# Attention cores with 8-column heads: products in row halves, masked maxima on VectorE, two column parts for the probability product

**Trace summary.** The page is one execution under the profiler, slowest core; times in us unless marked ns, Lnnn a source line. Parts: engine busy times, 40 slices in busy tenths (PEclk is TensorE's granted clock), DMA queues, the critical chain, the costliest instruction groups (busy, mean ns, idle before and its releaser), DMA issues. The chain is left out here.

```text
span 2419.5 us, 31456 instructions
## 1 busy us (share of the span) xinstructions
PE 1896.1 (78%) x8382; PEld 934.8 (39%) x8458; DVE 1774.8 (73%) x3305; ACT 1016.7 (42%) x1969; POOL 883.1 (36%) x835
## 2 busy tenths in 40 slices
PE   4989988989383798569996983898755888839997
PEld 2433333433162343422223441444621233337775
DVE  4788888787646775368883485874367999879998
ACT  1334333334232466025774101565145666525553
POOL 3567666666302133120001013232102666634443
PEclk8899999999686899679998897999685988859998
DMA  2000000000002652153430005541002000020000
GB/s 86 3 5 5 3 5 5 3 5 3 27 1 83 124 86 45 55 147 58 71 57 2 0 1 158 90 82 34 4 16 53 0 0 0 0 88 1 0 0 18
DMA packets 104886, 86.17 MB, mean 36 GB/s; under 512 B 20978, under 2 KB 99316, under 8 KB 104148
## 3 DMA queue, kind: packets, MB, share of 16 engines
q1 hardware_dynamic: 104788, 85.02, 15.8%
HBM read 46.71 MB, written 19.92 MB: 28 GB/s over the span
## 5 line engine op out<-in xcount | busy, mean ns | idle before, releaser
L503 PE MATMUL bank<-stg_kM_st,stg_q_st 128*128 128x512 bf16 (+3 forms) x726 | 240.1, 340 | 67.6 <-PEq L265 53.0
L2168 ACT ACTIVATE l0a_core_probs<-bank 128x512 f32<-128x512 f32 x256 | 152.1, 598 | 326.4 <-PE bank L2081 320.6
L521 PE MATMUL bank<-stg_q_st,stg_kE_st 128*128 128x512 bf16 (+3 forms) x748 | 236.6, 332 | 20.3 <-ACT l1f_core_probs L584 6.1
L1483 POOL TENSOR_TENSOR l3scan_hc<-l3scan_state,l3scan_c_sb 128x512 f32<-128x512 f32 x128 | 162.2, 1270 | 81.9 <-DVE l3scan_state L1465 74.2
L555 DVE TENSOR_REDUCE l1f_core_rowmax<-bank 128x1 f32<-128x512 f32 x256 | 158.8, 679 | 36.6 <-PE bank L503 27.5
L2008 DVE TENSOR_REDUCE l0a_core_rowmax<-bank 128x1 f32<-128x512 f32 x256 | 168.8, 664 | 18.9 <-PE bank L1988 17.2
L1423 PE MATMUL bank<-l3scan_hc,ident 128*128 128x512 f32 x256 | 152.9, 688 | 30.2 <-DVE l3m_zs L1475 21.0
L584 ACT ACTIVATE l1f_core_probs<-bank 128x512 f32<-128x512 f32 x256 | 139.3, 598 | 80.9 <-PE bank L521 77.1
L2198 POOL TENSOR_TENSOR l0a_core_total<-l0a_core_total,l0a_core_probs 128x1024 f32<-128x1024 f32 x64 | 155.0, 2422 | 8.6 <-ACT l0a_core_probs L2168 1.6
L1988 PE MATMUL bank<-l0a_core_k_hi,l0a_core_q_split 128*128 128x512 f32 x256 | 150.4, 595 | 9.2 <-DVE l0a_core_rowmax L2008 5.4
L1465 DVE TENSOR_TENSOR_SCAN l3scan_state<-l3scan_decay,bank 128x512 f32<-128x512 f32 x128 | 153.9, 1208 | 1.5 <-ACT l3scan_decay L1445 1.5
(11 more groups left out here) (503 smaller groups left out, 4354.1 us busy)
## 6 DMA issues: line engine op xcount, KB each, us to landing
l3g_w<-in_l3f_w SPq DMA_DIRECT2D x18, 256.0 KB, 5.9
stg_v_st<-l1a_v_v_pad SPq DMA_DIRECT2D x16, 256.0 KB, 5.1
stg_v_st<-l1f_v_v_pad SPq DMA_DIRECT2D x16, 256.0 KB, 5.1
stg_v_st<-l2a_v_v_pad SPq DMA_DIRECT2D x16, 256.0 KB, 4.9
stg_q_st<-l1a_q_scr SPq DMA_DIRECT2D x16, 192.0 KB, 3.4
stg_kM_st<-l1a_k_scr SPq DMA_DIRECT2D x16, 192.0 KB, 4.3
stg_kE_st<-l1a_k_scr SPq DMA_DIRECT2D x16, 192.0 KB, 4.9
stg_q_st<-l1f_q_scr SPq DMA_DIRECT2D x16, 192.0 KB, 3.4
```

Of the source, the lines that this page charges most:

```text
L503: mm = nc.tensor.matmul(out[:, 0:keys_to(qt)], q_st[g][:, h, qt * P:(qt + 1) * P], kM_st[g][:, h, 0:keys_to(qt)], start=True, stop=not causal)
L521: nc.tensor.matmul(e_bank[s % E_BANKS][:, q_from(kt):SEQ], kE_st[g][:, h, kt * P:(kt + 1) * P], q_st[g][:, h, q_from(kt):SEQ], start=True, ...
L1483: nc.gpsimd.tensor_tensor(hc[n % HC_RING][:, :], state[n % RING][:, :], c_sb[n % RING][:, :], ALU.mult).then_inc(hc_done, 1)
L2168: nc.scalar.activation(probs[p % 2][:, kt, h, :], e_bank[(p + s + (s >= SUM_AT)) % 2][:, :], ACT.Exp, scale=scale).then_inc(exp_done, 1)
```

**Timings so far.**

| what | value |
| --- | --- |
| median of the runs | 2423.06 us |
| the profiled execution's own time | 2421.45 us |
| its span in the trace | 2419.5 us |
| granted TensorE clock over the span | 0.874 of full speed |
| TensorE busy | 1896.1 us (78%) |
| VectorE busy | 1774.8 us (73%) |
| ScalarE busy | 1016.7 us (42%) |
| exponentials of l1a, first to last | 811.0 to 963.7 us |
| exponentials of l1f, first to last | 1097.8 to 1296.8 us |
| exponentials of l2a, first to last | 1526.9 to 1680.6 us |

**Task.**

```python
q, k, v = heads(x @ Wq), heads(x @ Wk), heads(x @ Wv)        # (4, 16, 512, 8)
logits = jnp.einsum('bhqd,bhkd->bhqk', q, k) / sqrt(8)
logits = logits + (1.0 - tril) * -1e10                        # l1a and l2a only
attn = jax.nn.softmax(logits, axis=-1)
out = jnp.einsum('bhqk,bhkd->bhqd', attn, v)
out = merge_heads(out) @ Wo
```

**Change tried.** Each staged tile keeps two heads in rows 0 to 63 and two in rows 64 to 127 (48 rows of terms and the two rows of maxima from row 48 of each half), and successive products alternate between the halves. Maxima and scores use the same k tile; v is read where it lies and no longer copied to a staging tile. The mask product is gone: in the causal layers VectorE adds the mask and takes the maximum in one TENSOR_TENSOR_REDUCE, which writes its sums back to PSUM. Maxima go 28 steps ahead of the scores rather than 32, the bank use is 4 for maxima and 3 for scores in the steady part and 7 in the lead-in, and the maxima are turned right after the last one of a unit. The product with v comes in two column parts for all key tiles of l1f and for the first two of the causal layers. Two kinds of products whose results nobody reads are added: four 128x512 fp32 ones ahead of the first score, and one of 384 columns before each causal transpose. Loops over sequences are unrolled.

```diff
+def load_group(eng, b, g, qk_scr, staging, staged):
+    q_st, k_st = staging
+    tokens = slice(b * SEQ, (b + 1) * SEQ)
+    q_rows, k_rows = (scr.rearrange("j (d h) t -> (j d) h t", h=HEADS) for scr in qk_scr)
+    for r in range(2):
+        heads, rows = slice(GROUP * g + 2 * r, GROUP * g + 2 * r + 2), slice(HALF_ROWS * r, HALF_ROWS * r + TERM_ROWS)
+        eng.dma_start(q_st[g][rows, :, :], q_rows[:, heads, tokens]).then_inc(staged[g], 16)
+        eng.dma_start(k_st[g][rows, :, :], k_rows[:, heads, tokens]).then_inc(staged[g], 16)
...
+                nc.vector.memset(mask[:, 0:SEQ - P], 0.0)
+                nc.vector.tensor_copy(mask[:, SEQ - P:SEQ], w["mask"][:, :])
...
-    q_st = [st.sb(f"q_st{s}", [P, GROUP, SEQ], BF16) for s in range(SLOTS)]
-    kM_st = [st.sb(f"kM_st{s}", [P, GROUP, SEQ], BF16) for s in range(SLOTS)]
-    kE_st = [st.sb(f"kE_st{s}", [P, GROUP, SEQ], BF16) for s in range(SLOTS)]
-    v_st = [st.sb(f"v_st{s}", [P, TPS, GROUP, 32]) for s in range(SLOTS)]
...
+    q_st, k_st = ([st.sb(f"{n}{s}", [P, 2, SEQ], BF16) for s in range(SLOTS)] for n in ("q_st", "k_st"))
...
-    E_BANKS, M_BANKS = (4, 2) if causal else (2, 4)
...
+    AHEAD = STEPS + 3 * STEPS // 4
...
-        mm = nc.tensor.matmul(out[:, 0:keys_to(qt)], q_st[g][:, h, qt * P:(qt + 1) * P], kM_st[g][:, h, 0:keys_to(qt)],
-                              start=True, stop=not causal)
...
+    def half(r):
+        return slice(HALF_ROWS * r, HALF_ROWS * r + TERM_ROWS)
+    def with_max(r):
+        return slice(HALF_ROWS * r, HALF_ROWS * (r + 1))
+    def m_step(n):
+        i, s = divmod(n, STEPS)
+        qt, j, r = TPS - 1 - s // GROUP, s % GROUP // 2, s % 2
+        return i, s, qt, j, r, 2 * TPS * r + TPS * j + qt
+    def e_step(n):
+        i, s = divmod(n, STEPS)
+        kt, j, r = s // GROUP, s % GROUP // 2, s % 2
+        return i, s, kt, j, r, 2 * r + j
+    M_LAST = STEPS * UNITS
+    bank_of, before = {}, {}
+    def give_banks():
+        held = {}
+        def give(key, banks, n):
+            bank = banks[n % len(banks)]
+            bank_of[key], before[key] = env.bank[bank], held.get(bank)
+            held[bank] = key
+        every, maxima, scores = (0, 1, 2, 3, 4, 5, 6), (0, 1, 2, 3), (4, 5, 6)
+        for n in range(STEPS):
+            give(("m", n), every, n)
+        give(("t", 0), every, STEPS)
+        for n in range(STEPS, AHEAD):
+            give(("m", n), every, n + 1)
+        used = 0
+        for n in range(0, M_LAST, 2):
+            for k in range(2):
+                give(("e", n + k), scores, n + k)
+            if turns_at(n):
+                give(("t", turns_at(n)), maxima, used)
+                used += 1
+            for k in range(2):
+                if n + k + AHEAD < M_LAST:
+                    give(("m", n + k + AHEAD), maxima, used)
+                    used += 1
+    def turns_at(n):
+        i, s = divmod(n + AHEAD - 2, STEPS)
+        return i - 1 if s == 0 and i <= UNITS else 0
...
+    def pe_m(pe, n):
+        i, s, qt, j, r, _ = m_step(n)
+        g = i % GROUPS
         if s == 0:
...
+            pe.wait_ge(staged[g], 64 * (i // GROUPS + 1))
+        wait_bank(pe, ("m", n))
+        nc.tensor.matmul(bank_of["m", n][:, 0:keys_to(qt)], q_st[g][half(r), j, qt * P:(qt + 1) * P], k_st[g][half(r), j, 0:keys_to(qt)],
+                         start=True, stop=True).then_inc(m_ready, 1)
+    def pe_t(pe, i):
+        pe.wait_ge(max_done, STEPS * (i + 1))
+        wait_bank(pe, ("t", i))
         if causal:
...
+            nc.tensor.matmul(bank_of["t", i][:, P:SEQ], env.ident[:, :], env.xT[:, P:SEQ], start=True, stop=True)
+        nc.tensor.transpose(bank_of["t", i][0:STEPS, 0:P], rowmax[i % 2][:, :], env.ident[:, :]).then_inc(turned, 1)
+    def pe_e(pe, n):
+        i, s, kt, j, r, _ = e_step(n)
+        g = i % GROUPS
         if s == 0:
...
+            pe.wait_ge(m_rows[g], 32 * M_PARTS * (i // GROUPS + 1))
+        wait_bank(pe, ("e", n))
+        nc.tensor.matmul(bank_of["e", n][:, q_from(kt):SEQ], k_st[g][with_max(r), j, kt * P:(kt + 1) * P],
+                         q_st[g][with_max(r), j, q_from(kt):SEQ], start=True, stop=True).then_inc(e_ready, 1)
+    def pe_v(pe, i, kt, part):
+        b, g = divmod(i, GROUPS)
+        whole = causal and kt >= 2
+        if whole and part:
+            return
+        if part == 0:
+            if causal:
+                pe.wait_ge(masked, TPS * i + kt + 1)
+            else:
+                pe.wait_ge(exp_done, STEPS * i + GROUP * (kt + 1))
+            if kt == 0 and i:
+                pe.wait_ge(o_kept, i)
+        middle = (q_from(kt) + SEQ) // 2
+        cols = slice(q_from(kt), SEQ) if whole else (slice(q_from(kt), middle), slice(middle, SEQ))[part]
+        for h in range(GROUP):
+            mm = nc.tensor.matmul(o_bank[32 * h:32 * (h + 1), cols], v_pad[:, TPS * b + kt, GROUP * g + h, :],
+                                  probs[:, kt, h, cols], start=kt == 0 and part == 0, stop=kt == TPS - 1 and (whole or part == 1))
+        if whole or part:
+            mm.then_inc(pv_done, 1)
+    def pe_keep_busy(pe):
+        for _ in range(4):
+            nc.tensor.matmul(o_bank[:, :], env.ident[:, :], env.xT[:, 0:SEQ], start=True, stop=True)
+    def dve_max(dve, n):
+        i, s, qt, j, r, col = m_step(n)
+        dve.wait_ge(m_ready, n + 1)
+        src, out = bank_of["m", n][:, 0:keys_to(qt)], rowmax[i % 2][:, col:col + 1]
         if causal:
...
+            nc.vector.tensor_tensor_reduce(out=src, in0=src, in1=mask[:, SEQ - keys_to(qt):SEQ], scale=1.0,
+                                           scalar=-3.0e38, op0=ALU.add, op1=ALU.max, accum_out=out).then_inc(max_done, 1)
         else:
...
...
+    def act_exp(act, n):
+        i, s, kt, _, _, h = e_step(n)
+        if s % GROUP == 0 and i:
+            act.wait_ge(pv_done, TPS * (i - 1) + kt + 1)
+        act.wait_ge(e_ready, n + 1)
+        nc.scalar.activation(probs[:, kt, h, q_from(kt):SEQ], bank_of["e", n][:, q_from(kt):SEQ], ACT.Exp,
+                             scale=scale).then_inc(exp_done, 1)
+        if s == GROUP and i:
+            act_keep(act, i - 1)
...
+            for n in range(STEPS):
+                pe_m(pe, n)
+            pe_t(pe, 0)
+            for n in range(STEPS, AHEAD):
+                pe_m(pe, n)
+            pe_keep_busy(pe)
+            for n in range(0, M_LAST, 2):
+                i, s, kt = e_step(n)[0:3]
+                for k in range(2):
+                    pe_e(pe, n + k)
+                if turns_at(n):
+                    pe_t(pe, turns_at(n))
+                for k in range(2):
+                    if n + k + AHEAD < M_LAST:
+                        pe_m(pe, n + k + AHEAD)
+                if s == GROUP - 2 and i:
+                    pe_v(pe, i - 1, TPS - 1, 0)
+                    pe_v(pe, i - 1, TPS - 1, 1)
+                elif s % GROUP == GROUP - 2 and kt:
+                    pe_v(pe, i, kt - 1, 0)
+                elif s % GROUP == 0 and kt >= 2:
+                    pe_v(pe, i, kt - 2, 1)
+                elif s == 0 and i:
+                    pe_v(pe, i - 1, TPS - 2, 1)
+            pe_v(pe, UNITS - 1, TPS - 2, 1)
+            pe_v(pe, UNITS - 1, TPS - 1, 0)
+            pe_v(pe, UNITS - 1, TPS - 1, 1)
...
```

More of the change, by code:

```diff
@@ L31 @@
 TERM_ROWS = len(Q_TERMS) * DH
-MAX_ROW = 64
+HALF_ROWS = 64
+MAX_ROW = TERM_ROWS
 M_PARTS = 2
@@ L225, in all_sent, with attention8_prep @@
         eng.wait_ge(sem, 16 * len(TERM_RUNS[0]) * len(range(i, units, len(sent))))
[L228 to L239, removed]
+def load_group(eng, b, g, qk_scr, staging, staged):
[6 more added lines that the diff above has]
+        eng.dma_start(k_st[g][rows, :, :], k_rows[:, heads, tokens]).then_inc(staged[g], 16)
+def attention8_prep(env, st, cfg, qk_scr, v_pad, staging, staged, part, sent, mask):
     nc, tag = env.nc, cfg["tag"]
@@ L244, in attention8_prep @@
     weights = dict(cfg["weights"])
-    if consts:
+    if mask is not None:
         weights["mask"] = "causal_mask"
@@ L280, in _ @@
                         sp.wait_ge(sent[i], 16 * len(TERM_RUNS[0]))
-                    sp.wait_ge(v_kept, 1)
                 if u > 2 and u % 2:
-                    load_group(sp, 0, u // 2 - 1, qk_scr, v_pad, staging, staged)
+                    load_group(sp, 0, u // 2 - 1, qk_scr, staging, staged)
             if not cfg["send_late"]:
@@ L433, in _, with attention8_core @@
         def _(dve):
[L434 to L439, removed]
+            for tile in k_st:
+                for r in range(2):
+                    nc.vector.memset(tile[HALF_ROWS * r + 32:HALF_ROWS * (r + 1), :, :], -1.0)
         @block.gpsimd
         def _(pool):
[L443 to L448, removed]
+            for tile in q_st:
+                for r in range(2):
+                    nc.gpsimd.memset(tile[HALF_ROWS * r + 32:HALF_ROWS * (r + 1), :, :], 0.0)
+    return q_st, k_st
+def attention8_core(env, st, cfg, qk_scr, v_pad, o_raw, staging, staged, sent, mask):
```

(177 more changed lines are left out.)

1 line of the change is left out of this document (removed).

**Outcome.** Run time went down by 2.6%.

The kernel takes 2359.67 us (median; 2357.7 to 2361.61) against 2423.52 us for the kernel before on the same chip: a ratio of 0.9739 (95% interval 0.9722 to 0.9756), 64 us less. The profiled execution has a span of 2355.8 us at a mean clock of 0.866. The ratios compare executions at the usual granted clock, since single ones, of the kernel before too, ran at a lower clock and took longer.

A forecast was written before the change was run, and what follows sets the result against it. The prediction took TensorE to bound the kernel where the change acts, with VectorE becoming the limit in l1f. Its terms, 20 + 5 - 5 = 20 us saved, gave 2403 us, 2372 to 2432 in 8 of 10 cases.

The forecast's parts named there:

- the core of the non-causal attention: l1f, first maximum to last exponential: some 190 us against 215, 25 us saved, of which 20 counted.
- the two causal ones: Causal attention cores: dearer masked reductions and transpose waits use up VectorE's idle time; 0 to 3 us lost in each.
- everything else: Over the program: smaller staging tiles, fewer copies and less clearing save an estimated 5 us.
- TensorE bounds it, and overlapping halves make VectorE the limit: Steady l1f and l1a: TensorE busy 48.3 and 46.1 of 50 us; overlapping row halves should make VectorE the limit.
- splitting and waiting at the transposes: l1f: VectorE needs about 14 us for splitting and for waiting on the 16 transposes.
- the tail: End of l1f's core: 28 exponentials at 0.54 us each, 15 us.
- The waits at the transposes: Causal layers: the wait at each transpose, with its unread product, takes about another 1 us a unit.
- The price of the masked reduction: Causal layers: 0.67 us for the masked reduction against 0.62 for the plain, 0.05 more each, 13 us a layer.
- The way to the other side: Whole kernel: no overlap or a lower clock gives about 2434 us; slower by over 0.2% had chance 0.16.
- halves that do not overlap: First condition for about 2434 us: row halves do not overlap, so l1f stays at 12.4 us a unit.
- a lower clock under a lighter TensorE: Alternative condition for about 2434 us: lighter TensorE load lowers its clock from 1.00; causal layers lose 3 to 8 us each.

**Why the prediction was wrong.**

The forecast was 2403 us (2372 to 2432); the kernel took 2359.67. The direction and the main place of the gain were right, its size was not: 20 us forecast, 64 measured. The sum was 20 us from the core of the non-causal attention, 5 lost in the two causal ones, and 5 from everything else; all three terms were too low, and the miss of 44 us has these three parts.

**Main cause of the outcome.** Of the 64 us, 42.3 are the core of the non-causal attention (l1f), from first maximum to last exponential, from 220.3 to 178.0 us. There the change replaces a loop in which TensorE and ScalarE wait for each other by one in which VectorE hardly waits (busy 49.83 of 50 us). It takes three things together. Undone one at a time in the changed kernel, they leave that core at 220.2 us (neighbouring products from the same row half, so that they don't overlap; an estimated 7 us of these come from a lower granted clock in part of that trace), 214.9 us (two banks for scores instead of three) and 192.4 us (the product with v in one piece instead of two column parts), against 178.0 with all. With the overlap kept, but two banks and one piece, the core takes 240.9 us, more than before the change, and the kernel 0.9992 of the time before. So no single one is the cause: the overlap makes room on TensorE (a pair of 512-column products in 0.39 us instead of 0.60), and the third bank and the parts let ScalarE work through TensorE's product with v. No run undoes the rest of the change in this core (maxima 28 steps ahead instead of 32, transposes directly behind the last maximum, v read where it lies, unrolled loops), so what these bring is not shown.

**"TensorE bounds it, and overlapping halves make VectorE the limit": right in the end, incomplete as a mechanism.** In the non-causal core VectorE is now busy 49.83 of 50 us, and the halves do overlap. But a TensorE busy 97% before the change wasn't only out of capacity: its order of work left ScalarE idle (0.94 us at the product with v that was looked at), and then it waited for ScalarE's banks. The prediction never named the third score bank or the column parts, and they decide whether the overlap is worth anything. The step came true through parts of the change that the forecast gave no work to do, and so by luck: by the overlap alone VectorE would not have become the limit. In the causal cores it did not become the limit alone: VectorE still sits idle 21.9 us before the maxima of the first one, waiting for TensorE's products. The Trainium skill, in "TensorE: Matmul & The Clock Gate", Part 3 on packing small matmuls, says that small products placed in different tiles of the array, as in different row groups, run concurrently; the 0.39 us for a pair in two halves against 0.60 in one half agree. "Perfetto Trace Analysis" of the Trainium skill, under Matmuls, advises to rotate independent products through different PSUM banks so that emptying one overlaps the next; the 37 us that the non-causal core loses without the third bank agree.

**First mis-sized term, the core of the non-causal attention: 22 us.** The forecast took it as 215 us before and 190 after, and then counted only 20 of the 25. Before it had 220.3 us, 5 more: its first maximum starts 21.3 us ahead of the first exponential, and I had taken the 15 to 17 us of the causal layers. After it has 178.0 us, 12 less than 190. The 256 maxima are busy 154.4 us, not 158.8, since they follow each other almost without gaps; splitting and waiting at the transposes came to about 9 us, not 14; the tail was 15 us, as reckoned; and 158.8, 14 and 15 add up to 188, which was rounded up to 190. Counting 20 instead of 25, the last 5 us of the miss, had no row behind it.

**Second, the causal cores: 11 us.** The forecast was a loss of about 5 us over both; they gained 3.9 and 2.6. The forecast's own figures leave a gain: of 34.9 us that VectorE sat idle before the maxima of a layer, 13 were to go to dearer reductions and 16 to the transposes, which leaves 6, and yet 0 to 3 us lost were counted for each, without a row. The waits at the transposes were smaller besides: VectorE waited 8.0 us at the 16 of the first layer, 0.5 us a unit and not 1. The price of the masked reduction was nearly right: with plain maxima in its place the 256 of a layer are busy 107.2 us instead of 116.8, 0.04 us each against my 0.05. What I missed is that the reductions of the kernel before, with waits between them, were busy 116.5 us, and the same plain ones in the new order only 107.2: the mask took back a saving that I hadn't counted. VectorE's idle time before the maxima of the first causal layer fell from 34.9 to 21.9 us at the same time. Against that stands a cost for which the forecast had no term: the lead-in, from the first maximum to the first exponential, grew from 15.0 to 19.5 us in one causal layer and from 15.1 to 20.1 in the other, and is 14.2 in both without the products whose results nobody reads.

**Third, everything outside the cores: 10 us.** I gave it 5 us and it came to 14.9. Clearing the staging tiles took 6.8 us less, above all because four memsets of two rows at 1.76 us each are gone. Another 5.3 us lie ahead of that, in the first layer, whose code is unchanged: the clearing starts at 736.8 us instead of 742.1. In the six traces of the changed kernel with edits it starts at 737.5 to 741.0 us, with the same code up to there, so most of these 5.3 us is no more than the spread between executions, and no run shows it to be an effect of the change. That much of the gain is luck.

**The way to the other side** named two conditions. The first, halves that do not overlap, didn't arise; when it is brought about by taking neighbouring products from the same half, the kernel still is at 0.9938 of the time before. The second, a lower clock under a lighter TensorE, is held off by the products whose results nobody reads: without them the granted clock in the first causal core is 0.91 to 0.93 instead of 1.00. It wouldn't have cost anything on balance. Without them the kernel took 2345.59 us, 14 us less than with them: the causal cores became 8.1 and 8.8 us shorter, 5.3 and 5.9 of these in the lead-in up to the first exponential, and VectorE's waits for transposes fell from 19.0 to 5.0 us over the three cores.

**What to carry to other kernels.**

When two engines hand banks to each other, look in the timeline at what the consumer does during the producer's longest piece: its idle time there, times the number of pieces (here 0.94 us at 64 pieces, 60 us), is about the most that a further bank or a cut of that piece can bring by itself, and a faster producer alone may bring nothing. Pairing products to overlap them also pairs their banks: with the product with v in one piece, this core took 240.9 us with two banks and 192.4 with three. A clock at 1.00 wasn't worth the products that stood between an engine and its data here; compare the times with and without them.

**What the hardware showed that was not expected.**

- The granted clock can fall while TensorE is busy. With neighbouring products from the same row half it was 0.73 between 900 and 952 us of the trace although TensorE was busy 50.37 of 52 us, and 0.50 (1.2 GHz) between 927 and 947 us with TensorE busy 19.89 of 20; in the 20 us before that it was busy 19.06. No run shows that the order of the products brings this about: one execution of the kernel before also had a mean clock of 0.693, and took 2627.61 us.
- Reductions that follow each other closely overlap at their ends and are busy less in sum. The 256 plain ones of the non-causal core (128x512 each) are busy 154.4 us where VectorE sat idle 10.2 us before them, 159.2 at 17.6 us idle (product with v in one piece) and 163.4 at 38.5 us idle (one piece and two banks); the mean of one goes from 670 to 682 and 684 ns. In a causal core the plain ones are busy 107.2 us in the new order against 116.5 in the old, 8% less, but there the order of the widths changed too.
- Going from products over 64 rows to 32-column strips and back costs no more time than from products over 128 rows. With the product with v in one piece, the next score starts 1.00 us after it (1169.65 to 1170.65 in that trace), as long as before the change (1153.90 to the next score's weight load at 1154.90). A part of 256 columns is followed by the next score 0.57 us after its start (1155.82 to 1156.39 in the trace after), so 256 columns more take 0.43 us, and 0.14 us of either do not depend on the columns.
